# Packing the small loads of a perceiver kernel into three arrays and pacing its first chunks

### Which function is being tuned?

```python
# x: (4, 64, 1024), ctx_4096: (4, 1024, 1024)
def fake_quant(x, scale, zp):
    q = jnp.clip(jnp.round(x / scale + zp), 0.0, 255.0)
    return (q - zp) * scale
x = x + fake_quant(_layernorm(x), x1_scale, x1_zp) @ fake_quant(ctx_4096, x2_scale, x2_zp)
x = x + _L0_attn_ref(_layernorm(x), w_qkv, w_o)            # 32 heads of 32, 8 kv heads, rope, causal
x = x + _L0_ffn_ref(_layernorm(x), weight, bias, gate_w, in_channel_scale, out_channel_scale)  # sign(weight)
x = x + _L1_xattn_ref(_layernorm(x), ctx_4096, Wq, Wk, Wv, Wo)   # K, V from concat([ctx, latents])
x = x + _L1_attn_ref(_layernorm(x), w_qkv, w_dense)        # 32 heads of 128, 8 kv heads, causal
x = x + _L1_ffn_ref(_layernorm(x), ...)                    # 4-bit gate, up, down; silu(gate) * up
```

### What does the change do?

Fifteen small loads become four (`x`, three constants and eleven others before). `first` holds x, the two constant matrices and the scales (772 columns, 3,088 bytes a row); `later` holds the index tables, masks and selectors; `l0` holds what the first layer's attention and feed-forward need; `scales0` stays alone. SyncE issues chunk 2 when the first half chunk has landed, chunk 3 after the second, chunk 4 and then `first` after chunk 1 is whole, and chunks 5 to 9 once chunk 2 has landed. Waits for x and for the constants both become a wait for `first`.

```diff
-SMALL = 16 * 11
+SMALL = 16 * 3
...
+def columns(widths):
+
+    return [(sum(widths[:i]), w) for i, w in enumerate(widths)], sum(widths)
+
+
+FIRST_PARTS, FIRST_COLS = columns([HALF, P, P, 4])
+LATER_PARTS, LATER_COLS = columns([2 * PACK + ND, S, S, 32, 4, 96, 4])
+L0_PARTS, L0_COLS = columns([2 * HD0, HALF, KT * 8])
...
-        x = sb("x", [P, HALF], F32)
+        first = sb("first", [P, FIRST_COLS], F32)
+        x, ident, swap, par = (first[:, c:c + n] for c, n in FIRST_PARTS)
+        later = sb("later", [P, LATER_COLS], I32)
+        gT, mask, own, iota, blockmask, spread_of, level = (later[:, c:c + n] for c, n in LATER_PARTS)
...
-            sp.dma_start(x[:], a["x"]).then_inc(x_in, 16)
-            for dst, src in ((ident[:], "ident"), (swap[:], "swap"), (par, "small")):
-                sp.dma_start(dst, a[src]).then_inc(const_in, 16)
-            for g in range(2, FIRST["q0"]):
+            sp.wait_ge(w_first[0], 16)
+            load(2)
+            sp.wait_ge(w_first[1], 16)
+            load(3)
+            landed(sp, 1)
+            load(4)
+            sp.dma_start(first[:], a["first"]).then_inc(first_in, 16)
+            landed(sp, 2)
+            for g in range(5, FIRST["q0"]):
                 load(g)
-            for dst, src in ((mask[:], "mask"), (rope.rearrange("p a c -> p (a c)"), "rope"), (blockmask, "blockmask"),
-                             (bias, "bias"), (scales0[0:8], "scales0"), (gate0.rearrange("p k e -> p (k e)"), "gate0"),
-                             (own[:], "own"), (iota[:], "iota"), (gT[:], "g_rows"), (spread_of[:], "spread_of"),
-                             (level, "level")):
+            for dst, src in ((later[:], "later"), (l0, "l0"), (scales0[0:8], "scales0")):
                 sp.dma_start(dst, a[src]).then_inc(small_in, 16)
...
-            G.wait_ge(const_in, 48)
+            G.wait_ge(first_in, 16)
...
-                    M.wait_ge(const_in, 48)
+                    M.wait_ge(first_in, 16)
                     ln_swap(0)
...
-            V.wait_ge(x_in, 16)
+            V.wait_ge(first_in, 16)
             ln_stats(0)
-            V.wait_ge(const_in, 48)
+            V.wait_ge(first_in, 16)
             dchain.mark(V.reciprocal(rcp1, par[:, 0:1]))
```

More of the change, by code:

```diff
@@ L116, in build @@
         V, A, M, G = nc.vector, nc.scalar, nc.tensor, nc.gpsimd
-        x = sb("x", [P, HALF], F32)
+        first = sb("first", [P, FIRST_COLS], F32)
+        x, ident, swap, par = (first[:, c:c + n] for c, n in FIRST_PARTS)
+        later = sb("later", [P, LATER_COLS], I32)
+        gT, mask, own, iota, blockmask, spread_of, level = (later[:, c:c + n] for c, n in LATER_PARTS)
+        mask, own, iota, blockmask, spread_of, level = (t.bitcast(F32) for t in (mask, own, iota, blockmask, spread_of, level))
         ln = sb("ln", [P, HALF], F32)
@@ L123, in build @@
         xTl = sb("xT_lo", [P, KT, S], BF16)
-        ident = sb("ident", [P, P], F32)
         identh = sb("ident_bf16", [P, P], BF16)
-        swap = sb("swap", [P, P], F32)
-        own = sb("own", [P, S], F32)
-        mask = sb("mask", [P, S], F32)
         st = sb("st", [P, 192], F32)
@@ L167, in build @@
         split_hi_done, split_lo_done, w_used = sems("split_hi_done split_lo_done w_used")
-        const_in, small_in, x_in, pads_set = sems("const_in small_in x_in pads_set")
+        first_in, small_in, pads_set = sems("first_in small_in pads_set")
         dve_step, = sems("dve_step")
@@ L252, in xT_of @@
             return xT[:, k, :]
-        par = column(4)
         rcp1, rcp2, ss = column(1), column(1), column(1)
@@ L355, in build @@
         vblk = c1(KV0 * 64, F32).rearrange("p (j c) -> p j c", j=KV0)
-        rope = c1(2 * HD0, F32).rearrange("p (a c) -> p a c", a=2)
-        blockmask = column(4)
         sm_max, sm_sum = column(16), column(16)
@@ L362, in build @@
             "pt_dve0 av_done0 av_act0 av_dve0")
-        bias = c1(HALF, F32)
+        l0 = c1(L0_COLS, F32)
+        rope, bias, gate0 = (l0[:, c:c + n] for c, n in L0_PARTS)
+        rope = rope.rearrange("p (a c) -> p a c", a=2)
+        gate0 = gate0.rearrange("p (k e) -> p k e", k=KT)
         oscale = c1(HALF, F32)
         scales0 = c1(2 * D, F32).rearrange("p (a c) -> p a c", a=2)
-        gate0 = c1(KT * 8, F32).rearrange("p (k e) -> p k e", k=KT)
         routeT = c1(P, F32)
@@ L451, in build @@
         hot3 = Carve(region_a, at_hot3 * 2)(n_tables * P)
-        gT, iota = sb("gT", [P, n_tables], I32), sb("iota", [P, 32], F32)
-        spread_of, level = sb("spread_of", [P, 96], F32), column(4)
         gTf, gTn = column(n_tables), column(n_tables)
@@ L1617, in shared_of @@
     gd[:, 0:RI] = f["L1_ffn_down_g_idx"].reshape(RI, PACK).T
+    spread_of = [np.where(part < 3, q % g, -1) for q, g in ((np.arange(32), 8), (np.arange(64), 21)) for part in (q // g,)]
+    level = [part >= k for k in (1, 2) for part in (rows % 32 // 8, rows % 64 // 21)]
+    gate = f["L0_ffn_gate_w"].T.reshape(KT, P, 8).transpose(1, 0, 2).reshape(P, KT * 8)
     g = np.concatenate([f["L1_ffn_gate_g_idx"].reshape(P, PACK).T.reshape(-1),
                         f["L1_ffn_up_g_idx"].reshape(P, PACK).T.reshape(-1), gd.reshape(-1)])
[L1620 to L1624, removed]
-        "mask": np.where(keys[None, :] <= (rows % S)[:, None], 0.0, -3.0e38).astype(np.float32),
-        "rope": c(np.concatenate([rope, rope], 0)),
-        "blockmask": (rows[:, None] // HD0 == np.arange(4)[None, :]).astype(np.float32),
-        "bias": halves(np.broadcast_to(f["L0_ffn_bias"], (S, D))),
+    g = c(g.reshape(-1, P).T).astype(np.int32)
@@ new lines, in shared_of @@
+    par = np.concatenate([f["L0_xattn_x1_scale"], f["L0_xattn_x1_zp"], f["L0_xattn_x2_scale"], f["L0_xattn_x2_zp"]])
+    fixed = {
+        "first": np.concatenate([np.eye(P, dtype=np.float32), np.eye(P, dtype=np.float32)[(rows + S) % P],
+                                 np.broadcast_to(par, (P, 4))], 1),
+        "mask": np.where(keys[None, :] <= (rows % S)[:, None], 0.0, -3.0e38).astype(np.float32),
+        "later": np.concatenate([np.broadcast_to(np.arange(32, dtype=np.float32), (P, 32)),
+                                 (rows[:, None] // HD0 == np.arange(4)[None, :]).astype(np.float32),
+                                 np.broadcast_to(np.concatenate(spread_of).astype(np.float32), (P, 96)),
+                                 np.stack(level, 1).astype(np.float32)], 1),
+        "g": g,
+    }
@@ L1629, in shared_of @@
+    return fixed, {
+        "l0": c(np.concatenate([np.concatenate([rope, rope], 0), halves(np.broadcast_to(f["L0_ffn_bias"], (S, D))), gate], 1)),
         "scales0": c(np.stack([f["L0_ffn_in_channel_scale"], f["L0_ffn_out_channel_scale"]], 1)),
-        "gate0": c(f["L0_ffn_gate_w"].T.reshape(KT, P, 8).transpose(1, 0, 2).reshape(P, KT * 8)),
-        "iota": c(np.broadcast_to(np.arange(32, dtype=np.float32), (P, 32))),
-        "g_rows": c(g.reshape(-1, P).T),
         "s3_gu": c(np.concatenate([spread(permuted(f[f"L1_ffn_{n}_scales"]), 32, 2) for n in ("gate", "up")], 1)),
-        "spread_of": c(np.broadcast_to(np.concatenate([np.where(part < 3, q % g, -1) for q, g in ((np.arange(32), 8), (np.arange(64), 21))
-                                                       for part in (q // g,)]).astype(np.float32), (P, 96))),
@@ L1636, in shared_of @@
-        "level": np.stack([part >= k for k in (1, 2) for part in (rows % 32 // 8, rows % 64 // 21)], 1).astype(np.float32),
         "s_gu": np.stack([permuted(f["L1_ffn_gate_scales"]), permuted(f["L1_ffn_up_scales"])]),
@@ L1646, in inputs_of_cores @@
     c = np.ascontiguousarray
-    shared = shared_of(f)
-    batches = [{"x": halves(f["x"][b]), "stream": stream_of(f, b)} for b in range(B)]
+    fixed, shared = shared_of(f)
+    batches = [{"first": c(np.concatenate([halves(f["x"][b]), fixed["first"]], 1)), "stream": stream_of(f, b)} for b in range(B)]
     own = []
@@ L1652, in inputs_of_cores @@
         s = f["L1_ffn_down_scales"][:, n]
-        own.append({"own": np.eye(P, dtype=np.float32)[:, h * S:(h + 1) * S].copy(), "s_d": rows_of(s, 32), "s3_d": spread(s, 64, 1),
+        mine = np.eye(P, dtype=np.float32)[:, h * S:(h + 1) * S]
+        own.append({"later": np.concatenate([fixed["g"]] + [c(t).view(np.int32) for t in (fixed["mask"], mine, fixed["later"])], 1), "s_d": rows_of(s, 32), "s3_d": spread(s, 64, 1),
                     "z_d": rows_of(f["L1_ffn_down_qzeros"][:, h * OWN // PACK:(h + 1) * OWN // PACK], 32),
```

### What does the profiler show before the change?

One profiled execution on the slowest core, in us unless ns is written; L12 is line 12 of the kernel. 1 busy time (PEld: TensorE's weight loads), 2 busy tenths in 40 slices (PEclk: granted clock), 3 DMA queues, 4 the chain that ended last, 5 costly groups with the idle time before them and its releaser, 6 DMA issues.

```text
span 503.5 us, 7033 instructions; the slowest of 8 cores (494.8 to 503.5 us)
## 1 busy us (share of the span) xinstructions
PE 450.7 (90%) x2935; PEld 217.0 (43%) x2957; DVE 275.8 (55%) x455; ACT 128.6 (26%) x253; POOL 64.2 (13%) x80
## 2 busy tenths in 40 slices
PE   2598999999999899999999969998867869989997
PEld 1364845737444244555666633333322224222263
DVE  2478463585440534855555430127752986989862
ACT  3375123303021134644444420221101010010000
POOL 0000000000026868880000000000000000000000
PEclk9889999999999899999999998999999987999999
DMA  8999999246189999975555578999999920000000
GB/s 197 321 331 267 341 341 339 111 162 257 36 322 311 295 307 336 331 258 169 167 169 171 178 275 246 323 330 339 337 341 348 356 91 1 1 1 0 1 1 10
DMA packets 17858, 109.75 MB, mean 218 GB/s; under 512 B 3459, under 2 KB 3875, under 8 KB 5387
## 3 DMA queue, kind: packets, MB, share of 16 engines
q1 hardware_dynamic: 17107, 104.82, 62.7%
q0 software_dynamic: 720, 4.49, 2.9%
HBM read 109.17 MB, written 0.13 MB: 217 GB/s over the span
## 4 chain that ended last, share of the span: by engine, by line
PE 66%; DMA 17%; DVE 13%; ACT 2%; issue 1%; SPq 1%; DVEq 0%
PE ps L184 20%; DMA ring<-in_stream 17%; PE ps L311 8%; PE ps L314 7%; PE ps L978 7%; PE ps L821 5%; PE ps L811 3%; PE ps L743 3%; DVE ring L1511 3%; PE ps L921 2%; PE ps L1009 2%; DVE ring L1325 1%; DVE region_a L1391 1%; DVE region_a L298 1%; PE ps L961 1%
## 5 line engine op out<-in xcount | busy, mean ns | idle before, releaser
L184 PE MATMUL ps<-ring,xT 128*64 128x512 f32 (+1 forms) x480 | 108.2, 596 | 4.0 <-DMA ring<-in_stream 2.9
L1511 DVE TENSOR_TENSOR ring<-region_a,ps 128x918 f32<-128x918 int16 (+1 forms) x48 | 52.0, 1107 | 19.8 <-PE ps L921 18.4
L311 PE MATMUL ps<-region_a 128*128 128x256 bf16 x384 | 47.7, 283 | 16.6 <-DVE region_a L298 14.7
L184 PEld LDWEIGHTS ps<-ring,xT 128*64 128x64 f32 x480 | 33.6, 140 | 62.7 <-issue 52.6
L311 PEld LDWEIGHTS ps<-region_a 128*128 128x128 bf16 x384 | 38.5, 102 | 26.7 <-DVE region_a L298 15.1
L978 PE MATMUL ps<-ring,xT 128*64 128x459 f32 (+1 forms) x192 | 46.8, 583 | 0.0
L314 PE MATMUL ps<-region_a 128*128 128x512 bf16 x184 | 45.6, 394 | 0.9 <-issue 0.7
L184 PE MATMUL ps<-ring,region_b 128*64 128x512 f32 x128 | 31.0, 605 | 8.6 <-DMA ring<-in_stream 8.5
L1154 ACT CAST region_a<-ps 128x512 bf16<-128x512 f32 (+1 forms) x48 | 21.4, 482 | 45.4 <-PE ps L811 45.4
L184 PE MATMUL ps<-ring,region_a 128*64 128x512 f32 x128 | 30.8, 604 | 0.0
L821 PEld LDWEIGHTS ps<-region_b,region_a 128*128 128x128 bf16 (+1 forms) x432 | 24.1, 97 | 14.8 <-issue 9.7
(11 more groups left out here) (202 smaller groups left out, 514.8 us busy)
## 6 DMA issues: line engine op xcount, KB each, us to landing
ring<-in_stream SPq DMA_DIRECT2D x96, 1024.0 KB, 16.0
region_a<-in_qw POOLq DMA_DIRECT2D x1, 2752.0 KB, 15.3
ring<-in_stream SPq DMA_DIRECT2D x4, 512.0 KB, 7.3
stage<-in_s_gu POOLq DMA_DIRECT2D x9, 144.0 KB, 7.2
region_b<-in_qd SPq DMA_DIRECT2D x1, 512.0 KB
x<-in_x SPq DMA_DIRECT2D x1, 256.0 KB, 11.1
region_c<-in_bias SPq DMA_DIRECT2D x1, 256.0 KB
region_b<-in_qd SPq DMA_DIRECT2D x1, 176.0 KB
```

Of the source, the lines that this page charges most:

```text
L184: ins = M.matmul(out[half(h), 0:n], lhs(c * kts + k), w[:, k, h * n:(h + 1) * n], start=(first and k == 0), stop=(last and k == kts - 1), ...
L311: ins = M.matmul(out[:, hh * 256:(hh + 1) * 256], wkv[w][:, k, head * P:(head + 1) * P], ctxT[a_][:, c % 2, k, :], start=(f and hh == 0), ...
L1511: V.tensor_tensor(w_slot(i)[0:rows, :, 0:w], code, ps[0:rows, expand_bank(i):expand_bank(i) + 2, 0:w], ALU.mult).then_inc(weight_made, 1)
```

### How long did it take before?

| | |
|---|---|
| median of 3 runs | 503.78 us |
| the profiled execution | 505.32 us, span of its slowest core (core 4) 503.5 us |
| spans of the 8 cores | 494.8 to 503.5 us |
| TensorE matmul busy, share of the span | 450.7 us, 90% |
| VectorE busy | 275.8 us, 55% |
| ScalarE busy | 128.6 us, 26% |
| chain that ended last | TensorE 66%, DMA 17%, VectorE 13%, issue on SyncE 1% |
| HBM read | 109.17 MB |

### What happened to the run time?

Slower: a run takes 1.2% more time than it did.

The changed kernel takes 510.85 us (median of 4 runs) against 503.77 us for the kernel before in the same measurement. The ratio is 1.0119, with a 95% interval of 1.0077 to 1.016: slower by 1.2%. The profiled execution took 511.29 us, and its slowest core, now core 5, spans 509.5 us.

A forecast was written before the change was run, and what follows sets the result against it. Loads and VectorE's program order bound the slowest core: `first` at 22 us (or about 20) plus 0.69, about 0.5 and 1.2 resumes TensorE at 22.5 to 24.5, against 22.69, the rest shifting along: 504.5 us, between 500 and 509.

The forecast's parts named there:

- the split of chunk 2 would have to wait for every load up to the packed one: VectorE's low split of chunk 2, behind the statistics of x, waits for half chunks, whole chunks and `first`: 5.4 MB.
- the landing of the packed load: Loads on the slowest core: `first` lands at 22 us, or about 20 if the early rate rises.
- The sum: Landing of `first`: of 5.4 MB, 4.8 MB are moved by 20 us, the rest at 325 GB/s takes 2 us.
- The lower end of the forecast: Landing of `first` at about 20 us, if the rate in the first ten rises without the narrow rows.
- TensorE would resume at 22.5 to 24.5 us: Key/value projection, slowest core: landing plus 0.69 statistics, about 0.5 tiny operations, 1.2 split; 22.69 before, so no gain.
- shifts along: After the turn: the chain of TensorE and later loads moves as a whole with the resumption.
- the same 18.5 us: Slowest core, from TensorE's resumption to the turn: unchanged at 18.5 us, the clock of 0.66 returning after the longer idle.
- a loss of up to 5 us: Another core, which resumed at 19.39 after 0.58 us of idling, loses up to 5 us.
- core 0's 8 us: The core that resumed at 19.39 ended 8 us earlier than the slowest, set against its loss of up to 5 us.
- The chance of 0.18 for slower by over 1%: Whole kernel: slower by over 1% 0.18, within 1% 0.64, faster by over 1% 0.18.
- 2 us of spread: TensorE's resumption on the slowest core, forecast as the range 22.5 to 24.5 us.
- several microseconds: Loads of chunks 2 to 4: fewer issues and pacing should bring them in earlier by several microseconds.

### Why was the prediction too low?

The main cause of the measured outcome: the change sends x out behind chunks 2 to 4 instead of ahead of them, while VectorE's program still takes the statistics of x before it splits chunk 2, so TensorE waits for x. With nothing but that order changed in the kernel before, it took 509.79 us against 504.43 (ratio 1.0109); with x put back ahead of the chunks in the changed kernel, it took 503.76 us (ratio 0.999). The time was forecast at 504.5 us, between 500 and 509, and measured at 510.85.

- **That the split of chunk 2 would have to wait for every load up to the packed one was right, and it is the mechanism.** VectorE waits 8.4 to 9.3 us for the packed load on the eight cores. When two of the splits were put ahead of the statistics, with the loads as late as ever, the kernel took 503.47 us. VectorE's wait blocks what stands behind it, although ScalarE started on chunk 2 at 18.6 us. The Trainium skill, "TensorE: Matmul & The Clock Gate", section "Architectural detail: the array is 16× 32×32, not 1× 128×128", says that ScalarE and VectorE take their queues strictly in order; the trace agrees: VectorE idles 9.20 us, and in the last 6.7 of them the split of chunk 2, next but a few in its program, had all its data (ScalarE's part of the first half was done at 19.7, `first` came at 26.4).
- **The step that failed is the landing of the packed load: forecast at 20 to 22 us, measured at 22.0 to 26.4 on the eight cores.** The sum divided the bytes up to the end of `first` by the rate of the loads. It took a chunk for 1.0 MB, but 1,024 KB are 1.05 MB, so 5.64 MB stood there and not 5.4; at the measured rates that gives 22.7 us. The lower end of the forecast let the rate of the first ten us rise without the narrow rows; it stayed at 185 GB/s, and on the slowest core before only one of those rows had been moved by 10 us. The larger part is that a load is complete only with its last piece. The trace has 16 completion marks for each of these loads (the load's semaphore going up by one). On the slowest core, those of `first` come from 21.89 to 26.38 us: half of them by 22.7, where the sum puts the load, and the last 3.7 us later. Chunk 5, issued 6.4 us after `first`, has its own first mark at 24.45, so later loads were moved meanwhile: by 26.4 us the core had moved 1.85 + 2.92 + 6.4 us at 326 GB/s = 6.9 MB, 1.2 MB more than 5.64. The same stood in the trace before (marks of chunk 2 from 14.95 to 20.31 us, half of them by 16.6; 4.9 MB moved by 20.3 us, with 3.5 MB up to its end), and the sum left it out.
- **That TensorE would resume at 22.5 to 24.5 us inherits the error: it resumes at 24.1 to 28.5, and on the slowest core at 28.47 instead of 22.69.** In the mean of the eight cores it resumes 5.8 us later (26.1 against 20.2), the product with the context chunks starts 5.9 us later (45.2 against 39.3), and from there to the end it takes the same time (459.7 us against 460.3). That what follows "shifts along" was right. It holds for every version: where x comes early or two splits come first the product starts at 38.9 to 39.3 us in the mean, with the order alone changed at 45.0, and from there to the end all six kernels that were run take 459.7 to 460.7 us.
- **That it takes "the same 18.5 us" from there to the turn held on the slowest core: 18.7 us before and after** (18.5 was a slip, since 41.39 less 22.69 is 18.7). It did not hold for a core that had idled little, for which a loss of up to 5 us was forecast: core 0 resumes 4.7 us later and then takes 18.2 us to the turn, against 15.8 before, since TensorE starts again at the lower of its clock levels, 1.2 GHz instead of 2.4 (mean granted clock from 20 to 30 us 1.00 before and 0.66 after; twelve matmuls take 2.74 us against 1.48). The Trainium skill, "TensorE: Matmul & The Clock Gate", section "Part 1: The HAM clock gate (the "warmup" mystery)", says that the default is the throttled state and that activity lifts it; the trace agrees, with twelve matmuls at 2.74 us after the idle stretch of 5.71 us and at 1.48 us after one of 0.58. Most of these 2.4 us come back: core 0 then waits 0.56 us for ScalarE's copy of the turned rows instead of 2.32, and starts the product 5.4 us later. It ends 8.5 us later; where the other 3.1 us come from stays open.
- **Counting on the room of cores that ended early was the other weak point.** The forecast treated core 0's 8 us as a reserve and worked with core 4, the slowest before. But seven of the eight cores ended later, by 1.0 to 14.7 us, and the slowest was now core 5, the fastest before; core 4 itself ended 0.6 us earlier (502.9 us). The slowest of eight sets the time, whichever it is.
- **The chance of 0.18 for slower by over 1% was too small.** The forecast gave the resumption 2 us of spread, as for one core; over the eight cores it spreads over 4.4 us, and the late ones set the time.
- **The gain that was forecast for chunks 2 to 4, "several microseconds", was 1.5 to 1.8 us in the mean of the cores.** By an estimate, 1.2 us of that come from the 0.39 MB of `first` (at 325 GB/s), which no longer go ahead of them. Packing took the issues of the later small loads from 23 us of SyncE to 2, but changed the end by nothing that can be told from zero: pacing alone gave a ratio of 1.0005, pacing and packing with x in its old place 0.999.

Why no version was faster by more than 0.3%, though chunk 2 comes earlier: with two splits put first TensorE reaches the turn at 33.9 to 35.2 us, 1.9 us earlier in the mean of the cores than before. Then it waits 2.7 to 4.3 us, because ScalarE copies the turned rows after it has quantized the last context chunk, on which it could start at 37.25 us on the slowest core, when that had landed. In the kernel before seven of the eight cores already go on at 38.0 to 39.8 us there, after 1.0 to 3.1 us of such waiting. This is read from the traces; that moving the copy ahead of the quantization would free the time was not tried and is not shown.

### What carries over to other kernels?

When loads are reordered, follow every engine's program in order and look at its first instruction that needs each load: a small load that goes out behind large ones blocks all work behind its wait, also work whose data are there. Move the wait with the load (here, two splits ahead of the statistics cost nothing), or leave the small load first: by an estimate, 0.39 MB ahead of the chunks cost little more than a microsecond at 325 GB/s, while x behind three chunks cost 5.4 us (509.79 against 504.43). To estimate a landing, count the bytes ahead of the load and add what the trace shows between the middle and the last of a load's completion marks, on the worst core; and forecast the slowest of all cores, not the core that was slowest in one trace.

### What did the runs show of the hardware that was not expected?

- A load lands later than the sum of the bytes up to its end gives. On the eight cores, the last of the 16 completion marks of `first` comes 2.0 to 4.5 us after the first of them, and loads issued later are moved meanwhile: 1.4 MB beyond the sum for chunk 2 in the kernel before and 1.2 MB for `first` after, some 4 us at 325 GB/s, both on the slowest core. The Trainium skill, "DMA: Bandwidth & Descriptors", section "Why a DMA increments its semaphore by 16 and not by 1", says that a load runs on up to 16 engines that finish independently, and that it has landed only when all of them have counted. The trace agrees with its 16 marks at different times; which engine is late, and why, stays open.
- Eleven small loads in place of three took 21 us more of SyncE's time without any effect on the end that can be told from zero. Narrow rows (16 to 2,048 bytes) did not lower the rate by much either: in the second ten us, in which nearly all of x and the constants were moved before, the slowest core moved 296 GB/s with them and 292 without.
